# Delta-rule attention with a routed expert layer: rows gathered per tile through an index made by one-hot products, the transposed x kept on the chip, and a new order of ramp and tail

**Profiler page.** One profiled execution on the slowest core, in us unless ns is written; L12 is line 12 of the kernel. 1 busy time (PEld: TensorE's weight loads), 2 busy tenths in 40 slices (PEclk: granted clock), 3 DMA queues, 4 the chain that ended last, 5 costly groups with the idle time before them and its releaser, 6 DMA issues.

```text
span 886.8 us, 21906 instructions
## 1 busy us (share of the span) xinstructions
PE 787.5 (89%) x8834; PEld 654.5 (74%) x8834; DVE 514.9 (58%) x1141; ACT 348.0 (39%) x736; POOL 365.9 (41%) x381
## 2 busy tenths in 40 slices
PE   3866379999999999999999999999999999996543
PEld 1344358888888888888888888888888878784432
DVE  5323555555555656555555556565655766666757
ACT  4701123444444443544444444435434434342212
POOL 4438663434344334234333443342343252524435
PEclk9979679999999999999999999999999999996555
DMA  9962140442543433534424434335344232004732
GB/s 321 381 248 102 54 174 6 165 171 108 188 147 133 169 135 130 198 132 158 177 109 177 158 129 171 136 126 203 132 153 181 96 132 98 19 2 155 248 96 84
DMA packets 44964, 130.86 MB, mean 148 GB/s; under 512 B 4608, under 2 KB 26240, under 8 KB 34880
## 3 DMA queue, kind: packets, MB, share of 16 engines
q1 hardware_dynamic: 41312, 119.74, 37.7%
q0 software_dynamic: 3552, 9.72, 3.0%
HBM read 105.02 MB, written 23.89 MB: 145 GB/s over the span
## 4 chain that ended last, share of the span: by engine, by line
PE 82%; DVE 6%; POOL 5%; issue 4%; ACT 2%; DMA 1%; SPq 0%; DVEq 0%; POOLq 0%; ACTq 0%
PE bank L453 17%; PE bank L464 16%; PE bank L524 6%; PE bank L496 6%; PE bank L484 6%; PE bank L433 4%; PE bank L431 4%; PE bank L432 4%; PE bank L657 3%; POOL sorted_x_d L1614 3%; PE bank L558 3%; PE bank L578 3%; PE bank L568 2%; PE bank L378 2%; PE bank L506 1%
## 5 line engine op out<-in xcount | busy, mean ns | idle before, releaser
L453 PE MATMUL bank<-xsT,wts 128*128 128x128 f32 x1248 | 175.3, 282 | 0.0
L453 PEld LDWEIGHTS bank<-xsT,wts 128*128 128x128 f32 x1248 | 156.7, 192 | 17.8 <-issue 17.2
L464 PE MATMUL bank<-wts,hT 128*128 128x256 f32 x624 | 169.4, 390 | 0.0
L1270 DVE TENSOR_TENSOR Pm<-bank,lvl_mask 128x256 f16<-128x256 f32 x192 | 72.7, 419 | 128.2 <-PE bank L558 126.9
L464 PEld LDWEIGHTS bank<-wts,hT 128*128 128x128 f32 x624 | 106.2, 191 | 12.6 <-issue 5.3
L1281 DVE TENSOR_TENSOR M<-bank,M 128x256 f16<-128x256 f32 x192 | 74.0, 420 | 56.3 <-PE bank L568 54.4
L933 ACT CAST Z<-bank 128x256 f16<-128x256 f32 x192 | 63.0, 375 | 97.7 <-PE bank L578 97.1
L1674 POOL TENSOR_TENSOR XTl<-f_t,XTh 128x512 f16<-128x512 f32 x32 | 37.0, 1157 | 130.8 <-DVE XTh L1215 130.7
L1691 POOL TENSOR_TENSOR ImM<-ident,M 128x512 f32<-128x512 f16 x32 | 36.3, 1155 | 107.5 <-DVE M L1281 107.5
L496 PE MATMUL bank<-xt,wq_sb 128*128 128x128 f32 x512 | 66.8, 286 | 4.0 <-DVE qT16l L1220 4.0
L496 PEld LDWEIGHTS bank<-xt,wq_sb 128*128 128x128 f32 x512 | 64.2, 200 | 7.5 <-issue 6.9
(11 more groups left out here) (197 smaller groups left out, 1917.4 us busy)
## 6 DMA issues: line engine op xcount, KB each, us to landing
wts<-in_fc SPq DMA_DIRECT2D x39, 1024.0 KB, 5.0
wts<-in_pj SPq DMA_DIRECT2D x39, 1024.0 KB, 7.6
sorted_x_d<-wts SPq DMA_DIRECT2D x11, 514.0 KB, 13.2
xs<-sorted_x_d SPq DMA_DIRECT2D x39, 128.5 KB
x_all<-in_x SPq DMA_DIRECT2D x8, 512.0 KB, 7.2
xnT_d<-wts SPq DMA_DIRECT2D x4, 1024.0 KB, 14.1
wts<-y_d SPq DMA_DIRECT2D x4, 1024.0 KB, 11.6
wts<-in_x SPq DMA_DIRECT2D x8, 512.0 KB, 6.2
```

Of the source, the lines that this page charges most:

```text
L453: ins = pe.matmul(psum[bank[n]][:, (c % 4) * P:(c % 4 + 1) * P], fcw[r][:, k, c * P:(c + 1) * P], xsT[:, k, :], start=(k == 0), stop=(k == ...
L464: ins = pe.matmul(psum[bank[0]][:, 0:D], hT[:, c, :], pjw[r][:, c, :], start=(c == 0), stop=(c == HC - 1))
L1270: dve.tensor_tensor(h4(Pm, b).rearrange("p h (n c) -> p h n c", c=s), half4(b).rearrange("p h (n c) -> p h n c", c=s), mask, ALU.mult).the ...
```

**Timings so far.**

| what | before |
|---|---|
| median of three runs | 887.62 us |
| the profiled execution, own time | 888.67 us |
| its span in the profile | 886.8 us |
| TensorE matmuls (PE) busy | 787.5 us (89%) |
| VectorE (DVE) busy | 514.9 us (58%) |
| ScalarE (ACT) busy | 348.0 us (39%) |
| GpSimd (POOL) busy | 365.9 us (41%) |
| chain of work that ended last | PE 82%, DVE 6%, POOL 5%, issue 4% |

**Task.**

```python
xn = layernorm(x)
# attention
q, k, v, g = xn @ Wq * SCALE, normalised(xn @ Wk), xn @ Wv, xn @ Wg
beta = sigmoid(xn @ Wb)
# for t: delta = (v_t - k_t^T S) * beta_t ; S += k_t delta^T ; o_t = q_t^T S
o = o * rsqrt(mean(o * o) + EPS) * norm_w
s = (o * (g * sigmoid(g))) @ Wo
# experts: the token's own expert is the argmax of xn @ router_w
y = square(relu(xn @ expert_fc[e])) @ expert_proj[e]
return x + s * silu(y)
```

**Change tried.**

- The normalised x (`xn`, token order) is stored to memory as it is; the sorted table, its padding, and the stored transposed copy with its loads per chunk are gone. The transposed x (`xT`, 4 MB) stays in the chip; s of a chunk is written over the xT of that chunk.
- The row of each token is split into tile number and row within the tile; two one-hot tensors of these are multiplied on TensorE (32 matmuls), which gives the token that belongs to each row of each tile. Each tile of rows is then gathered from `xn_d` by an indirect DMA of GpSimd, and its output is scattered to `y_d`.
- The logits are 4 small matmuls per chunk with xT as the stationary side, straight in token order. Every second row tile of the normalisation of odd chunks is done by VectorE. x arrives in five parts (2, 2, 4, 4, 4 chunks).
- K, Q, VG and the rest of `front` of chunk 0 stand between the transposes of the normalisation. `levels` of chunk 0 and `front` of chunk 1 share the ramp with the routing and with expert tile 0.
- Steps 1 to 14 hold 36 tiles (three in the first 8, two in the last 6), and tiles 37 and 38 stand in the tail beside `levels` of chunk 15.
- y is gated per tile: ScalarE takes the sigmoid of the tile, GpSimd multiplies, and then scatters. The final passes are left with one product (half of the chunks on GpSimd, half on VectorE) and one sum; the first half of x is loaded again early, in the middle of the kernel.
- For the last chunk no dS is made, and KS of chunk 15 comes before the levels of chunk 15 have ended.

Core of the diff, in code of the two sides:

```diff
-        for i, n in enumerate([3] * 11 + [2] * 3):
-            TILES[FIRST_JOINT + i] = range(taken, taken + n)
+        X_PARTS = [range(0, 2), range(2, 4), range(4, 8), range(8, 12), range(12, 16)]
+        FIRST_TILES, STEPS = 1, [3] * 8 + [2] * 6
+        assert FIRST_TILES + sum(STEPS) + 2 == NT
...
-                def load_rows(j):
-                    sp.dma_start(xs[j % RING][:], sorted_x_d[j * P:(j + 1) * P]).then_inc(rows_in[j % RING], 16)
...
+                def logits_of(c):
...
+                    for b in range(B):
+                        o = lg_first[:, 2 * c + b, :] if c < EARLY else lg_rest[:, 2 * (c - EARLY) + b, :]
+                        for k in range(KC):
+                            ins = pe.matmul(o, xT[:, c, b, k, :], wbr_sb[:, k, :], start=(k == 0), stop=(k == KC - 1))
...
+                def tokens_of_rows():
...
+                    for q in range(NQ):
+                        ins = pe.matmul(rows_ps, at_row[:, q, :], at_tile[:, q], start=(q == 0), stop=(q == NQ - 1))
...
+                def y_sigmoid(j):
+                    At(act, j).on(y_ok)
+                    act.activation(y_sg[j % RING][:], y_sb[j % RING][:], ACT.Sigmoid).then_inc(sg_ok, 1)
...
+                def rows_onehot(z):
...
+                    dve.tensor_tensor(at_row[:, q, :], numbers16[:].unsqueeze(1).to_broadcast(shape),
+                                      pos16[1][:, q].unsqueeze(2).to_broadcast(shape), ALU.is_equal).then_inc(at_row_ok, 1)
...
-                def send_x(q):
...
-                    pool.indirect_dma_start(
-                        out=sorted_x_d, out_offset=bass.IndirectOffsetOnAxis(ap=pos[:, q:q + 1].bitcast(U32), axis=0),
-                        in_=x_all[:, q, :], in_offset=None).then_inc(scattered, 16)
...
+                def rows(j):
...
+                        pool.indirect_dma_start(
+                            out=xs[j % RING][:], out_offset=None, in_=xn_d,
+                            in_offset=bass.IndirectOffsetOnAxis(ap=from_row[:, j:j + 1].bitcast(U32), axis=0)
+                        ).then_inc(rows_in[j % RING], 16)
...
+                def gate_y(j):
...
+                    pool.tensor_tensor(y, y, y_sg[j % RING][:], ALU.mult).then_inc(yg_ok, 1)
```

More of the change, by code:

```diff
@@ L247, in build_program, with steps, rows_normal @@
         H_BANK = [6, 7]
-        LGT_BANK, LG_BANK = [4, 5], 6
-        RANK_BANK, COUNT_BANK = 4, 5
-        lg_ps = psum[LG_BANK][:, 0:NQ * (H + E)].rearrange("p (q n) -> p q n", n=H + E)
+        TR_BANK = [0, 1, 6]
+        RANK_BANK, COUNT_BANK, LG_BANK = 3, 6, 7
+        lg_first = psum[RANK_BANK][:, 0:EARLY * B * (H + E)].rearrange("p (q n) -> p q n", n=H + E)
+        lg_rest = psum[LG_BANK][:, 0:(NCH - EARLY) * B * (H + E)].rearrange("p (q n) -> p q n", n=H + E)
         rank_ps = psum[RANK_BANK][:, 0:NQ * E]
[L252 to L259, removed]
+        rows_ps = psum[LG_BANK][:, 0:2 * NT].rearrange("p (z j) -> p z j", z=2)
+        ON_POOL = [1, 3, 5, 7, 9, 11, 13, 15]
+        def steps(step3, step2):
+            t = FIRST_TILES
+            for i, n in enumerate(STEPS):
+                (step3 if n == 3 else step2)(i + 1, t)
+                t += n
+        def rows_normal(c):
+            odd = (c + 1) // 2
+            return 2 * (c + 1) - odd, odd
         def take(gen, n):
@@ L820, in _, with experts, K @@
-                steps(pe, step, lambda: transpose_rows(0))
+                work = itertools.chain.from_iterable(expert_tile(j) for j in range(NT))
+                def experts(n):
+                    take(work, n)
+                def K(a, b):
+                    fr = At(pe, a)
+                    if a == 0:
+                        pe.wait_ge(wk_in, 16)
+                    pe.wait_ge(xT_ok, a + 1)
+                    fr.on(P32_ok[b], back=1)
+                    for k in range(KC):
+                        ins = pe.matmul(psum[KG_BANK[b]][:], xT[:, a, b, k, :], wk_sb[:, k, :],
+                                        start=(k == 0), stop=(k == KC - 1))
+                    ins.then_inc(Kp[b], 1)
@@ new lines, in Q @@
+                def Q(a, b):
+                    fr = At(pe, a)
+                    if a == 0:
+                        pe.wait_ge(wq_in, 16)
+                    pe.wait_ge(xT_ok, a + 1)
+                    if b == 0:
+                        fr.on(gate_ok[1], back=1)
+                    else:
+                        fr.on(qh_ok[0], ql_ok[0])
+                    for h in range(H):
+                        for k in range(KC):
+                            ins = pe.matmul(bank4(QV_BANK)[:, h, :], wq_sb[:, k, h * DK:(h + 1) * DK],
+                                            xT[:, a, b, k, :], start=(k == 0), stop=(k == KC - 1))
+                    ins.then_inc(Qp[b], 1)
@@ new lines, in L @@
+                def L(m, l):
+                    lv = At(pe, m)
+                    s = LEVELS[l]
+                    for b in range(B):
+                        if l == 0:
+                            lv.on(M0_ok[b])
+                        else:
+                            lv.stage(NL, l - 1, dM_ok[b], dZ_ok[b])
+                        for h in range(H):
+                            ins = pe.matmul(half4(b)[:, h, :].rearrange("p (n c) -> p n c", c=s),
+                                            XT[0][m % 2][:, H * b + h, :], evens(M[:, H * b + h:H * b + h + 1, :], s)[:, 0],
+                                            start=True, stop=True)
+                        ins.then_inc(Lp[b], 1)
@@ new lines, in F @@
+                def F(m):
+                    lv = At(pe, m)
+                    for b in range(B):
+                        lv.on(Xl_ok[b])
+                        lv.stage(NL, NL - 1, dZ_ok[b])
+                        for h in range(H):
+                            o = bank4(b)[:, h, :]
+                            pe.matmul(o, XT[1][m % 2][:, H * b + h, :], M[:, H * b + h, :], start=True, stop=False)
+                            ins = pe.matmul(o, XT[0][m % 2][:, H * b + h, :], M[:, H * b + h, :], start=False, stop=True)
+                        ins.then_inc(Fp[b], 1)
@@ new lines, in wo @@
+                def wo(c):
+                    ch = At(pe, c)
+                    if c == 0:
+                        pe.wait_ge(wo_ok, KC)
+                    ch.on(ogT_ok)
+                    for b in range(B):
+                        for k in range(KC):
+                            ins = pe.matmul(psum[CH_BANK][:, b * D:(b + 1) * D], ogT[:, b, k, :], wo_sb[:, k, :],
+                                            start=(k == 0), stop=(k == KC - 1))
+                    ins.then_inc(sp_, 1)
@@ new lines, in tail @@
+                def tail():
+                    KS(14)
+                    experts(6)
+                    U(14)
+                    experts(6)
+                    M0(15)
+                    experts(2)
+                    L(15, 0)
+                    O(14)
+                    Dm(15, 0)
+                    experts(1)
+                    T(15, 0)
+                    experts(2)
+                    L(15, 1)
+                    experts(1)
+                    dS(14)
+                    Dm(15, 1)
+                    experts(3)
+                    T(15, 1)
+                    experts(2)
+                    L(15, 2)
+                    experts(1)
+                    ogT_(14)
+                    Dm(15, 2)
+                    experts(2)
+                    T(15, 2)
+                    wo(14)
+                    L(15, 3)
+                    experts(2)
+                    Dm(15, 3)
+                    KS(15)
+                    T(15, 3)
+                    experts(1)
+                    L(15, 4)
+                    experts(2)
+                    Dm(15, 4)
+                    experts(1)
+                    T(15, 4)
+                    L(15, 5)
+                    Dm(15, 5)
+                    T(15, 5)
+                    F(15)
+                    Zc(15)
+                    U(15)
+                    O(15)
+                    ogT_(15)
+                    wo(15)
@@ L822, in _ @@
+                ramp()
+                steps(step3, step2)
+                tail()
             @block.scalar
@@ new lines, in tail @@
+                def tail():
+                    relu(37, 0)
+                    sq(37, 0)
+                    relu(37, 1)
+                    sq(37, 1)
+                    M0c(15, 0)
+                    M0c(15, 1)
+                    osq(14)
+                    keep_rows(38)
+                    dZ(15, 0, 0)
+                    dZ(15, 0, 1)
+                    keep_y(37)
+                    y_sigmoid(37)
+                    dZ(15, 1, 0)
+                    dZ(15, 1, 1)
+                    relu(38, 0)
+                    sq(38, 0)
+                    ogTc(14)
+                    relu(38, 1)
+                    dZ(15, 2, 0)
+                    dZ(15, 2, 1)
+                    sq(38, 1)
+                    s_cp(14)
+                    dZ(15, 3, 0)
```

(192 more changed lines are left out.)

2522 lines of the change are left out of this document (1269 added, 1253 removed).

**After the run.** New time over old: 0.9185, so faster.

The kernel takes 815.94 us (median of four runs, 814.29 to 816.45), against 887.88 us of the kernel before on the same chip (886.36 to 890.33). The ratio is 0.9185, with a 95% interval of 0.9169 to 0.9200: 72 us less. The profiled execution spans 814.5 us against 886.8 us, which is 72.3 us less.

The account below looks back on a forecast made before the run. The prediction took TensorE's work to bound the middle and latency the ramp and tail. 887.6 - 34 (ramp) - 26 (middle) - 22 (tail) = 805.6 us; it predicted 806 us, 788 to 828 in 8 of 10 cases.

Parts of the forecast that it names:

- The ramp: Start of the kernel, bound by latency: the middle was to start at about 102 us instead of 136, minus 34.
- The normalisation: In the ramp: with the front of chunk 0 running inside it, it was to stretch to about 60 us.
- Levels of chunk 0, routing and tile 0: In the ramp after the normalisation: together with the front of chunk 1 they were to take about 42 us more.
- The longer routing chain: In the ramp: one-hots, 32 matmuls, tokens and gather ahead of tile 0 might eat into the gain; no size given.
- The middle: 136 to 797 us before, TensorE without gap: 36 tiles instead of 39, minus 26 us if the order leaves no gaps.
- the price of a tile: In the middle: one expert tile was put at 8.8 us of TensorE, (175.3 + 169.4) / 39.
- The gating and the gathers: In the middle: moved to GpSimd and ScalarE, busy 180 and 203 of 470 us; no cost on the path.
- The tail: End of the kernel, bound by latency: 68 us instead of 90, minus 22.
- the step of chunk 15 with its two tiles: In the tail: two tiles (18 us) fill TensorE's gaps, step about 42 us; the work from U on about 26 us.
- The read of y: In the tail: it can only start after the last tile and might eat into the gain; no size given.
- The other side: GpSimd's queue puts gathers behind gatings waiting for ScalarE: about 6 us TensorE gap in each of 14 steps; slower 0.04.
- The 892 us: Whole kernel: about this time if those gaps came in 14 steps and the ramp gained nothing.

**Why the prediction came true, and where its steps missed.**

**The main cause.** The kernel became 72 us shorter since work was taken off the path of a ramp and a tail that were bound by waits, and since a middle in which TensorE is full got three tiles less. With the kernel before, less its 32 indirect sends from GpSimd's queue (which leaves out the experts' part of the output; plain DMAs of zeros moved about as many bytes), the first step with expert tiles began 21.1 us earlier and the whole took 866.6 instead of 888.3 us. With the changed kernel and only the front of chunk 0 put behind the normalisation (TensorE kept at its fast pace by unused products) these steps began 20.0 us later and the whole took 835.9 us, against 815.9 us of the changed kernel. With all 39 tiles in the middle it took 832.1 us, with the sigmoid in the final passes 825.5 us. None of these alone is the change; together they carry it. Ramp, middle and tail are parted here at VectorE's first operation on the state of chunk 0 and at that of chunk 14:

| stage | part | us | from |
|---|---|---|---|
| ramp | sends gone from GpSimd's queue | -21.1 | taken out of the kernel before |
| ramp | front of chunk 0 inside the normalisation | -20.0 | put back in the changed kernel |
| ramp | tile 0 | +5.9 | taken out of the changed kernel |
| ramp | the rest, longer routing among it | +1.8 | difference, not isolated |
| middle | three tiles fewer | -19.5 | put back |
| middle | gating per tile | +2.5 | taken out |
| middle | new order | -3.6 | difference, not isolated |
| tail | no sigmoid and second product at the end | -11.5 | put back |
| tail | two tiles | +1.0 | taken out |
| tail | the last chunk's chain | -2.2 | put back |
| tail | the rest (split of the products among it) | -5.6 | difference, not isolated |

The parts add up to the -72.3 us between the profiled executions, because each stage's rest is a difference; that they may be added is an assumption, as they were measured one at a time, and one of them in the kernel before. Each entry comes from single profiled executions. Four kernels with the changed middle gave 648.0 to 648.2 us for it, and three with the changed tail 63.2 to 63.6 us; but three with the same ramp, or nearly, started the middle at 101.5, 102.9 and 103.4 us. So entries of 1 or 2 us for the ramp say little, and of the 5.9 us for tile 0 only 2.1 us come behind its gather, where its matmuls stand. In the kernel that gave the 20.0 us, the routing stood behind the front in VectorE's order of work, so part of them may be the routing's wait.

**The ramp.** Forecast was that the middle starts at about 102 us instead of 136; it starts at 102.9 us. The number is right by luck: two of its terms were wrong and cancelled. The normalisation was to stretch to about 60 us with the front inside it; its last logits ended at 46.5 us. Levels of chunk 0, routing and tile 0 were to take about 42 us more; they took 56.4 us. Taking tile 0 out of the ramp let the middle start 5.9 us earlier, but 3.8 of these come ahead of the tile's first matmul, in work that both kernels have (in part at a granted clock of 1.00 instead of 0.87), so the tile's share stays open. The longer routing chain, named as a risk without a number, is in the 56.4 us: the chain of waits holds 6.25 us for the gather of that tile, and still 6.78 us in the kernel without a tile in the ramp. That the sends stand in front of GpSimd's other work was said, and was right: they were worth 21.1 us.

**The middle.** Forecast were 26 us from three tiles fewer, at 8.8 us for a tile; the middle became 20.6 us shorter. The term that was mis-sized is the price of a tile, which measured 6.5 us: 19.5 us for three. The rest of the difference is the gating, which cost 2.5 us, and the new order, which gave 3.6 us back. The forecast price was made by dividing the busy time of the two groups of matmuls (175.3 + 169.4 us) by 39. Matmuls are pipelined, and in the page the busy time of each piece of a run goes on to the end of its last matmul, beside the first matmuls of the next one. So such groups overlap: summed over all groups of TensorE's matmuls in the trace of the kernel before they make 1243 us, while the engine was busy 787.5 us. What a tile costs is the pitch. In the chain of waits of the changed kernel, 24 matmuls of the first kind take 2.76 us and 8 of the second 1.73 us:

```profile
751.00 2.76 PE bank L453 x24
...
755.44 1.73 PE bank L464 x8
```

That gives 32 x 0.115 + 16 x 0.216 = 7.1 us, an estimate that would have said 21 us for three tiles. The kernel before had the price too. One of its steps with three tiles, and one with two (stage, us, then busy us of PE, PEld, DVE, ACT, POOL, then granted clock, DMA share, GB/s):

```profile
625.17:674.00 48.83, 48.83 (x572) 42.23 (x572) 28.26 (x65) 21.09 (x46) 18.81 (x18) 1.00 0.42 152
717.41:761.24 43.83, 42.34 (x523) 35.45 (x522) 30.05 (x65) 18.29 (x39) 17.79 (x17) 1.00 0.32 116
```

The steps differ by 5.0 us, but the one with two tiles has 1.5 us without a matmul; TensorE's time differs by 48.83 - 42.34 = 6.5 us.

**The gating and the gathers.** They were forecast to cost nothing on the path, since ScalarE and GpSimd had time. With the gating taken out of the tiles the middle took 645.7 instead of 648.2 us, so it costs 2.5 us, 0.3 us in each step of three tiles. The gathers were not taken out by themselves.

**The tail.** Forecast was 68 us instead of 90, minus 22. Measured between the same points, it is 63.5 us instead of 81.8, minus 18.3. The boundary was set too early in the kernel before, at 797 us, where the last matmuls of the last tile still run (they end at 802.9 us) and the step of chunk 15 has not begun (805 us). After the change, the step of chunk 15 with its two tiles was to take 42 us up to U, and the rest 26 us; the matmuls of U start at 783.7 us, which makes 32.7 and 30.8 us, so here too one term was too large and the other too small. The read of y, also named as a risk, stands in the chain of waits, with 2.66 us for the scatter of the last tile and 5.47 us for the read. That two tiles fit into the gaps of TensorE was right: they cost 1.0 us. That leaving out the sigmoid helps was right, 11.5 us. That dS is not made brought little: with the last chunk's chain as before the whole took 817.2 us, at a ratio of 0.9194 against 0.9185 of the changed kernel.

**The other side.** Some 6 us of gap in each step, from gathers behind gatings in GpSimd's queue, did not come: TensorE had 2.4 us without a matmul in the whole middle. The 892 us given for that case are not what its terms make: 14 x 6 = 84 us on 805.6 us are 889.6 us, and with a ramp that gains nothing, 34 us more, 923.6 us. Of the prediction's readings, TensorE's share in the second stage of the ramp before the change is 66% (27.52 of 41.80 us), not about 60%.

In all 805.6 us were forecast as the sum and 815.9 us were measured. Between the profiled executions the forecast gain of 82 us was 72.3 us; of the 9.7 us that are missing, 5.4 us (26 - 20.6) are in the middle, 3.7 us (22 - 18.3) in the tail, and 0.6 us (34 - 33.4) in the ramp.

**What to carry to other kernels.**

Price a piece of work that is taken from a full TensorE by the pitch of its matmuls in a chain or timeline, or by the difference of TensorE's busy time between a step with it and a step without it (the step's own length hides it where the emptier step waits), not by its group's busy time divided by its count. A queue that is busy two thirds of the time can be the limit when its long items stand in front of short ones that everybody waits for: taking 32 sends of 1 us out of the ramp gave 21 us. Put whole units of work into a stage that waits, where it is waits that they fill, as in the tail here (1.0 us for two tiles, against 6.5 us each in the middle). And before a few microseconds are put down to a piece of work that was moved, see that they arise where it stood: of the 5.9 us by which the ramp became shorter without its tile, 3.8 us arose ahead of the tile's first matmul.

**What the runs showed of the hardware that was not expected.**

**TensorE's pace in the normalisation.** With only transposes and products 12 columns wide, a float32 weight load stayed at 333 ns (median) from 10.9 to 51.5 us, and with wide products between them at 192 ns. 333 ns is what such a load takes at the lower of TensorE's two levels (1.2 GHz of 2.4): in the tail of the kernel before, the loads of the output projection show it, and the window around the first of them has a granted clock of 0.50.

```profile
L657 PEld LDWEIGHTS bank<-wo_sb,ogT x16: 288/333/338, 833.1 to 876.7; 128*128 128x128 f32 x16
```

```profile
833.00:837.00 4.00, 4.00 (x18) 3.10 (x18) 1.87 (x4) 0.00 (x0) 0.00 (x0) 0.50 0.59 148
```

In the normalisation with only transposes and logits, however, every window from 10 to 60 us gave a granted clock of 1.00, as this one:

```profile
35.00:40.00 5.00, 5.00 (x26) 5.00 (x26) 0.00 (x0) 1.75 (x4) 0.00 (x0) 1.00 0.00 0
```

So the durations of the loads are what to look at, the more so in a ramp. With the front of chunk 0 behind the normalisation in both kernels, the slow pace cost 8.9 us up to the start of the steps between two profiled executions, and 0.7% of the whole, or 6.5 us (a ratio of 0.9462 against 0.9389).

**VectorE and GpSimd in the final passes.** These are VectorE's operations of the changed kernel in the tail in order of time (start, us, line, operation, count):

```profile
796.52 0.68 DVE L1578 TENSOR_TENSOR wts<-wts,x_first 128x512 f32<-128x512 f32 x1
797.12 1.75 DVE L1569 TENSOR_TENSOR wts<-wts,xT 128x512 f32<-128x512 f32 x1
798.79 3.20 DVE L1578 TENSOR_TENSOR wts<-wts,x_first 128x512 f32<-128x512 f32 x2
801.91 1.75 DVE L1569 TENSOR_TENSOR wts<-wts,xT 128x512 f32<-128x512 f32 x1
803.59 0.68 DVE L1578 TENSOR_TENSOR wts<-wts,x_first 128x512 f32<-128x512 f32 x1
```

and GpSimd's in the same stretch:

```profile
796.82 1.50 POOL L2051 TENSOR_TENSOR wts<-wts,xT 128x512 f32<-128x512 f32 x1
798.28 1.49 POOL L2045 TENSOR_TENSOR og<-og,orn 128x512 f32<-128x512 f32 x1
799.73 3.38 POOL L2051 TENSOR_TENSOR wts<-wts,xT 128x512 f32<-128x512 f32 x2
```

A product or sum of VectorE takes 0.68 us when GpSimd is idle. One that starts while GpSimd works on a 128x512 product takes up to 1.75 us, and ends 0.55 us after GpSimd's product does: at 798.87 us behind 798.32, and at 803.66 us behind 803.11. The Trainium skill, page "SBUF — State Buffer", section "SBUF: two separate sides", says that the two engines share a pair of ports, which the one that starts first holds for its whole instruction; for a VectorE operation with two inputs in SBUF it says so against a GpSimd operation that reads SBUF, as here. The trace agrees: the end of VectorE's operation is tied to the end of GpSimd's, and the 0.55 us between them are most of the 0.68 us of an undisturbed one. So half of the products on GpSimd did not come free; what the tail would take with all of them on VectorE was not tried.
